# Splitting each minimum and maximum of an in-loop sort into two operations of 256 columns

## The diff under test

Every minimum and every maximum becomes two operations over 256 columns: half of the blocks each, or, where the stage has one block, half of its width. The sort is advanced at every step instead of at every second, and the pauses are eight turns instead of four, so that the stages fall at the same steps as before, give or take one. The semaphore counts are doubled to match. Nothing else differs.

```diff
-    PAUSE, S0 = 4, 2
+    PAUSE, S0 = 8, 2
     def ops_up(i):
-        return 2 * NSTART + 2 * LB * i + i * (i + 1)
+        return 4 * NSTART + 4 * LB * i + 2 * i * (i + 1)
     def ops_down(i):
-        return ops_up(i) + 2 * (i + 1)
+        return ops_up(i) + 4 * (i + 1)
     def step_up(i):
-        return S0 + 2 * (ops_up(i) + 2 * PAUSE * i) - 2
+        return S0 + ops_up(i) + 2 * PAUSE * i - 1
     def step_down(i):
-        return S0 + 2 * (ops_down(i) + 2 * PAUSE * i + PAUSE) - 2
+        return S0 + ops_down(i) + 2 * PAUSE * i + PAUSE - 1
...
                 if n:
                     dve.wait_ge(s_so, n)
-                dve.tensor_tensor(b[:, :, 0, :], less, more[:, :, ::-1] if flip else more, ALU.min).then_inc(s_so, 1)
-                yield
-                dve.tensor_tensor(b[:, :, 1, :], more, less[:, :, ::-1] if flip else less, ALU.max).then_inc(s_so, 1)
-                yield
+                for out, x, y, op in ((b[:, :, 0, :], less, more, ALU.min), (b[:, :, 1, :], more, less, ALU.max)):
+                    y = y[:, :, ::-1] if flip else y
+                    blocks, width = RUN >> (bit + 1), 1 << bit
+                    for i in range(2):
+                        if blocks > 1:
+                            at = (slice(None), slice(i * blocks // 2, (i + 1) * blocks // 2), slice(None))
+                        else:
+                            at = (slice(None), slice(None), slice(i * width // 2, (i + 1) * width // 2))
+                        dve.tensor_tensor(out[at], x[at], y[at], op).then_inc(s_so, 1)
+                        yield
...
                         yield from substage(n, buf, bit, False)
-                        n, buf = n + 2, 1 - buf
+                        n, buf = n + 4, 1 - buf
...
-                if k >= S0 and (k - S0) % 2 == 0:
+                if k >= S0:
                     next(sorter, None)
```

## The computation

```python
# layer 1: x is 6250 x 256, src and dst hold 100000 edges
support = x @ hamilton
msgs = edge_weight[:, None] * support[edge_src]
out = jax.ops.segment_sum(msgs, edge_dst, num_segments=N)
mean, var = jnp.mean(out, axis=0), jnp.var(out, axis=0)
out = jnp.tanh((out - mean) * jax.lax.rsqrt(var + BN_EPS) * gamma + beta)
# layer 2: edge_index is 2 x 131072
h = (x_flat @ W_gat).reshape(M, HEADS, NUM_EXPERTS)
e = jax.nn.leaky_relu(a_src[src] + a_dst[dst], negative_slope=0.2)
ee = jnp.exp(e - jax.ops.segment_max(e, dst, num_segments=M)[dst])
alpha = ee / (jax.ops.segment_sum(ee, dst, num_segments=M)[dst] + 1e-16)
agg = jax.ops.segment_sum(h[src] * alpha[:, :, None], dst, num_segments=M).reshape(M, HEADS * NUM_EXPERTS) + b_gat
# layer norm, the best 2 of 4 experts, gated expert MLPs, residual sum
```

## The kernel as it stood

| what | value |
|---|---|
| time, median of 3 runs (lowest to highest) | 2420.39 us (2419.28 to 2426.38) |
| profiled execution: own time / span | 2429.27 us / 2427.5 us |
| TensorE busy | 1805.8 us, 74% |
| VectorE busy | 1002.9 us, 41% |
| ScalarE busy | 1014.9 us, 42% |
| GpSimd busy | 1687.0 us, 69% |
| the 782 gathers of the neighbour loop | first issued at 61.2 us, last at 1112.9 us |
| the sort's minima and maxima | 306 operations, 105.0 us + 105.0 us |

### One profiled run, no edit

One profiled execution on the slowest core, in us unless ns is written; L12 is line 12 of the kernel. 1 busy time (PEld: TensorE's weight loads), 2 busy tenths in 40 slices (PEclk: granted clock), 3 DMA queues, 4 the chain that ended last, 5 costly groups with the idle time before them and its releaser, 6 DMA issues.

```text
span 2427.5 us, 31504 instructions
## 1 busy us (share of the span) xinstructions
PE 1805.8 (74%) x8611; PEld 1514.9 (62%) x8611; DVE 1002.9 (41%) x3419; ACT 1014.9 (42%) x3213; POOL 1687.0 (69%) x1684
## 2 busy tenths in 40 slices
PE   1576777877777777775999999989898989860044
PEld 1566667767767766764887777766666766650033
DVE  8555545555555655565520222121212121212275
ACT  5655556656575566403532333322222222220033
POOL 2777777777777777772477777777777777777440
PEclk7555555555555555555579999999998999985577
DMA  8833333333333333344221221221212121211657
GB/s 254 234 94 98 94 96 100 99 97 100 99 99 100 98 98 98 98 118 128 83 62 41 58 57 39 53 57 34 57 34 58 33 58 33 58 42 23 227 189 282
DMA packets 144913, 229.45 MB, mean 95 GB/s; under 512 B 42314, under 2 KB 101465, under 8 KB 144644
## 3 DMA queue, kind: packets, MB, share of 16 engines
q0 software_dynamic: 65856, 112.98, 19.5%
q1 hardware_dynamic: 78916, 114.93, 13.7%
HBM read 166.83 MB, written 60.96 MB: 94 GB/s over the span
## 4 chain that ended last, share of the span: by engine, by line
POOL 64%; issue 20%; PE 6%; DVE 4%; DMA 3%; ACT 2%; POOLq 0%; DVEq 0%; SPq 0%; ACTq 0%
POOL regC L626 31%; POOL grow L652 31%; PE bank L1507 2%; PE bank L1539 1%; ACT regA L681 1%; POOL grow L666 1%; PE bank L1610 1%; PE bank L1530 1%; ACT regB L747 1%; PE bank L1521 1%; DMA regB<-x_d 1%; DMA regC<-x_d,regE 1%; PE bank L1483 0%; DVE iohi L890 0%; DVE regB L1403 0%
## 5 line engine op out<-in xcount | busy, mean ns | idle before, releaser
L626 POOL DMA_INDIRECT regC<-x_d,regE x782 | 814.5, 1042 | 285.7 <-issue 236.9
L652 POOL DMA_INDIRECT grow<-node_d,srt x784 | 760.8, 970 | 239.0 <-issue 239.0
L1507 PE MATMUL bank<-regC 128*128 128x64 f32 x3128 | 667.9, 402 | 312.2 <-DMA regC<-x_d,regE 295.2
L1507 PEld LDWEIGHTS bank<-regC 128*128 128x128 f32 x3128 | 639.9, 311 | 337.2 <-DMA regC<-x_d,regE 311.0
L698 ACT ACTIVATE ol<-iof,sint 128x128 bf16<-128x128 f32 x1024 | 405.3, 396 | 186.9 <-PE bank L1454 169.0
L1561 PE MATMUL bank<-regB,regC 128*128 (+2 forms) x1600 | 394.0, 400 | 63.1 <-ACT ol L791 63.1
L1118 DVE TENSOR_TENSOR regB<-regB,bank 128x128 f32 x782 | 223.9, 286 | 472.1 <-PE bank L1507 466.2
L1561 PEld LDWEIGHTS bank<-regB,regC 128*128 128x128 f32 x1600 | 304.0, 199 | 143.6 <-ACT ol L791 72.2
L1571 PE MATMUL bank<-regC,ol 128*128 128x256 f32 x1568 | 388.0, 391 | 0.5 <-ACT ol L791 0.5
L791 ACT ACTIVATE ol<-bank,b1s 128x256 f32<-128x256 f32 (+1 forms) x400 | 176.8, 476 | 480.3 <-PE bank L1572 470.9
L1571 PEld LDWEIGHTS bank<-regC,ol 128*128 128x128 f32 x1568 | 295.7, 194 | 71.9 <-issue 31.9
(11 more groups left out here) (292 smaller groups left out, 1380.1 us busy)
## 6 DMA issues: line engine op xcount, KB each, us to landing
y_d<-regA SPq DMA_DIRECT2D x49, 512.0 KB, 3.5
regB<-y_d SPq DMA_DIRECT2D x27, 512.0 KB, 6.2
x_d<-regA SPq DMA_DIRECT2D x14, 896.0 KB, 4.1
grow<-node_d,srt POOLq DMA_INDIRECT x784, 2.4
regC<-x_d,regE POOLq DMA_INDIRECT x782
sums_d<-regA SPq DMA_DIRECT2D x32, 384.0 KB, 3.4
regA<-in_x_dram SPq DMA_DIRECT2D x12, 896.0 KB, 11.1
regC<-y_d SPq DMA_DIRECT2D x21, 512.0 KB, 6.6
```

The source lines that it names most:

```text
L626: pool.indirect_dma_start(rows[:, k % RS, :], None, x1_d, bass.IndirectOffsetOnAxis(ap=step_src[:, k:k + 1], axis=0)).then_inc(s_row[g % R ...
L652: pool.indirect_dma_start(gslot(h)[:, t, :], None, node_d, bass.IndirectOffsetOnAxis(ap=srcu[:, h * HT + t:h * HT + t + 1], axis=0)).then_ ...
L1507: ins = pe.matmul(slot(k)[:, m * WN:(m + 1) * WN], rows[:, k % RS, m * P:(m + 1) * P], onehot[:, k % OS, :], start=True, stop=True)
```

## A guess before measuring

GpSimd's issue of gathers was taken to bound the kernel; of the gathers' 73 us excess, 19 to 36 us would be saved, taken as 28 us, with VectorE's extra 47 us off the path: 2392 us, between 2375 and 2415.

## Measured

Run time went down by 1.8%.

The changed kernel takes 2378.66 us (2373.11 to 2379.60), against 2420.48 us (2419.28 to 2426.38) for the kernel before beside it: a ratio of 0.9824, 95% interval 0.9809 to 0.9839, or 42 us less.

The account below looks back on a forecast made before the run.

Parts of the forecast that it names:

- The path: Neighbour loop: GpSimd's issue of gathers, 31% of the chain, bounds the kernel; whatever shortens a gather's issue shortens the kernel.
- The wait: Gathers beside the sort: each waits for what is left of the minimum or maximum it meets, less some 0.13 us.
- The cost on VectorE: Sort: operations of about 420 ns add 47 us busy time, off the path since VectorE idles 472 us before L1118.
- The size of the gain: Loop's gathers: their 73 us excess falls to 0.74 or 0.5 of itself, saving 19 to 36 us, taken as 28.
- the prediction's most favourable case: Gathers beside the sort: the hold truly halves, the loss falls to 0.5 of 73 us, saving 36 us.
- the rule of the square: Gathers beside the sort: the loss goes by the number of operations times the square of the hold.
- A loss in proportion to the sort's busy time: Rival, gathers beside the sort: loss 73 x 1.22 = 89 us, time 2436 us; slower by over 0.3% given 0.08.
- A loss that goes by number and length alone: Experiments' theory B, sort: when operations are issued is irrelevant; uneven rhythm keeps excess about 72 us, time within 0.3% of 2420 us.

## Review

### Why the prediction was right in its mechanism and low in its size

**The cause of the gain.** GpSimd's issue of 782 indirect gathers sets the length of the neighbour loop, and a gather that meets one of the sort's minima or maxima waits for it. Before, 207 gathers waited 0.344 us on average, 71 us in all; after, 160 waited 0.151 us, 24 us in all. The gathers' sum fell from 814.5 to 765.7 us, and the last gather of the loop started 49.1 us earlier. The median time fell by 42 us (2420.5 to 2378.7 us, ratio 0.9824, interval 0.9809 to 0.9839). With the halves issued back to back at every second step, so split but not spread, the kernel took 2374.0 us and its gathers 757.9 us: shorter operations are the cause, not their place at every step.

**The path: right.** The prediction said that the loop runs at GpSimd's pace and that every microsecond off the gathers comes off the kernel. The idle time before the gathers did not move (285.7 and 285.4 us), nor did the median gather (949 and 947 ns). In the profiles the gathers lost 48.8 us and the loop's end moved by 49.1 us; of that the medians show 42 us.

**The wait: right.** It said that a gather waits for what is left of the operation less some 0.13 us. For the 361 gathers, before and after together, that waited and had started during a sort operation, the operation's remainder less the wait was 0.11 to 0.15 us, 0.13 us at the median. It follows that the longest waits go with the length of the operation: 0.49 us before, 0.28 us after but for one. The accumulation's adds, of the same kind of instruction but with one operand in PSUM, delayed none. In some 115 gathers before and as many after, the moment 0.14 us after the start lay in such an add and in no sort operation, and their mean was within 0.002 us of the median gather. Two inputs in SBUF are not needed in every case, though: ahead of the sort, a gather also waited for an operation of VectorE's preparation with a single input, 1024 columns long, in the kernel before:

```profile
65.62 0.69 DVE L1001 TENSOR_SCALAR kint<-srt 128x1024 f32<-128x1024 int32 x1
66.01 1.12 POOL L626 DMA_INDIRECT regC<-x_d,regE  x1 [0.30 <-issue]
```

The operation had 0.30 us left, and the gather took 0.17 us more than 0.95 us, again 0.13 us less than what was left.

The Trainium skill, "SBUF — State Buffer", section "Who interferes with whom", states that a VectorE instruction with two SBUF inputs contends with a GpSimd instruction that reads SBUF, while one with at most one SBUF input outside the two-port modes does not. The trace agrees for the sort's operations, at which 207 gathers waited 0.344 us on average (the gather takes its index column from SBUF), and for the adds from PSUM, at which gathers stayed within 0.002 us of the median. The Trainium skill, "SBUF — State Buffer", section "SBUF: two separate sides", says that of two such instructions the one that starts first has the shared ports for its whole instruction. For VectorE that is close to what is seen. For the gather it is not: a sort operation that started 0.14 to 0.18 us after a gather, which runs for 0.95 us, took its usual 0.41 or 0.42 us; the measurement decides.

**The cost on VectorE: right.** 47 us more busy time were forecast, and it was 255.9 - 210.0 = 45.9 us, with 389.4 us of waiting still left before the accumulation's adds. A 256-column operation took 418 ns against an estimated 420.

**The size of the gain: the step that failed.** The prediction took the 73 us by which the gathers' sum exceeded 782 median ones. It scaled them by twice the square of the ratio of the holds (the part of a sort operation that a gather must wait for), to between 0.5 and 0.74 of them, and so took 28 us off. The excess counted in the same way fell to 782 x (979 - 947) ns = 25 us, a third, and the time by 42 us. That is more than the 36 us of the prediction's most favourable case, so it is luck that the time lies in the range of 2375 to 2415 us, 3.7 us above its lower end: no step of the working leads that far. Better sizes of the holds do not mend it. With the wait's 0.13 us taken off they are 0.56 and 0.29 us, and the rule of the square gives 2 x (0.29/0.56)^2 = 0.54, which is 39 us left. The rule is that of a random meeting, and the meetings before the change were not random. By chance, 306 operations with a hold of 0.56 us, against a gather every 1.34 us, cost 306 x 0.56^2 / (2 x 1.34) = 36 us; 71 us were lost. The same sum for after, 612 x 0.29^2 / (2 x 1.28) = 20 us, is near the 24 us found. So the excess of before had a second part, of some 35 us by this estimate, that the splitting removed.

**The second part is a rhythm.** The timeline of the kernel before shows it:

```profile
729.44 0.69 DVE L1022 TENSOR_TENSOR srt<-srt 128x512 f32<-128x512 f32 x1
729.57 1.37 POOL L626 DMA_INDIRECT regC<-x_d,regE  x1 [0.30 <-issue]
...
731.15 0.69 DVE L1024 TENSOR_TENSOR srt<-srt 128x512 f32<-128x512 f32 x1
731.25 1.41 POOL L626 DMA_INDIRECT regC<-x_d,regE  x1 [0.30 <-issue]
```

Steps come in bursts, and within a burst the sort's operations came 1.71 us apart. A gather that waits is done waiting 0.56 us after the operation's start, whenever it began itself; with its own 0.95 us and the 0.30 us of idle time its successor starts 0.56 + 0.95 + 0.30 = 1.81 us after that start, which is 0.10 us into the next operation, and so waits 0.46 us. The next gather waited too after 109 of the 207 that waited, but after only 96 of the 513 in the sort that did not; after the change it was 34 of 160 and 126 of 564, so that a wait no longer brought on another. Of 104 gathers that waited over 0.41 us, 47 were followed at once by another such. The rhythm was broken alone by issuing whole 512-column operations at the first two of every four steps: 65 gathers waited over 0.41 us, none was followed at once by another, the gathers' waits summed to 45 us, and the kernel took 2400.4 us, 21.6 us less than before with nothing shortened. A 256-column operation does not keep this rhythm: the successor of a gather that waited starts 0.29 + 0.95 + 0.30 = 1.54 us after the operation did. With operations 0.85 us apart in a burst that is some 0.17 us ahead of one, where no gather was seen to wait. The kernel before was profiled once, in an execution 8.9 us above its median (2429.3 against 2420.4 us), so a usual execution may lose somewhat less than 71 us; this is not shown.

**The rivals.** A loss in proportion to the sort's busy time would have made the kernel slower, 2436 us; busy time rose by 46 us and the loss fell by 47 us. A loss that goes by number and length alone is refuted by the uneven rhythm, which kept both.

**Why the profiles differ by 56 us and the medians by 42 us.** The windows from the last gather of the loop to the first scatter of the second layer, and from there to its first gather (start and end, length, busy time of TensorE and its weight loads, VectorE, ScalarE, GpSimd, then granted clock, DMA share, GB/s). Before:

```profile
1112.90:1169.70 56.80, 36.27 (x152) 30.01 (x152) 32.09 (x94) 32.69 (x59) 1.93 (x3) 0.56 0.35 112
1169.70:1246.10 76.40, 73.55 (x343) 68.38 (x342) 26.74 (x106) 36.84 (x91) 48.55 (x50) 0.55 0.27 70
```

After:

```profile
1063.80:1117.40 53.60, 31.39 (x158) 24.89 (x158) 32.52 (x95) 32.66 (x60) 1.88 (x2) 0.65 0.37 120
1117.40:1189.90 72.50, 68.84 (x338) 63.95 (x338) 25.80 (x104) 37.31 (x94) 48.52 (x51) 0.60 0.28 74
```

The same kernel as after, in another execution:

```profile
1064.50:1121.90 57.40, 35.63 (x150) 29.34 (x149) 31.84 (x93) 32.60 (x59) 1.94 (x3) 0.56 0.35 112
1121.90:1198.30 76.40, 73.54 (x344) 68.30 (x343) 26.70 (x106) 36.73 (x91) 48.57 (x50) 0.55 0.27 70
```

In the first profile of the changed kernel these stages ran at a mean granted clock of 0.65 and 0.60, and were 3.2 and 3.9 us shorter. In the second they ran at 0.56 and 0.55 and were as long as before, while the loop ended 48.4 us earlier all the same. So these 7 us of the first pair of profiles do not belong to the change: they came and went with the clock in one and the same kernel. What raised the clock there was not tested. Between the second profile of the changed kernel and the one of before the spans differ by 45.0 us; why the medians differ by 42 us and the ends of the loop by 48 to 49 us stays open.

### What to carry to other kernels

Where GpSimd issues indirect transfers back to back and bounds the time, the length of each VectorE instruction beside it can matter more than their sum: here half the columns cut 71 us of waiting to 24 us, although VectorE worked 46 us longer. The cost of meetings is counted from the trace, instruction by instruction, and compared with what chance gives. Here it was twice that, as two periods were in step, and shorter operations won more than the rule of the square says; uneven spacing alone won 21.6 us. The halves could stand back to back, since a waiting gather got in between them.

### What the runs showed of the hardware that was not expected

- A gather gets in between two VectorE operations that follow each other at once: beside pairs of 0.75 us in all, gathers waited 0.28 us at most.
- A gather could wait for an operation that started up to 0.10 us after it: beside 512-column operations in the uneven rhythm 16 of 19 such gathers did, and the longest took 1607 ns, 0.66 us over the median; in the changed kernel 1 of 23 did, and beside the back-to-back halves none of 18. In all these cases the one-hot build (L983) was running as the gather started; what decides between the two outcomes was not found. With a start 0.14 us or more after its own, it never waited.
- Who gets there first matters little to VectorE: sort operations of 256 columns that met the first moments of a gather took up to 0.47 us instead of 0.42 us, and the gather its 0.95 us.
